# All feed-forward products split, and the variance of a step on POOL

## What was changed

All 15 slots of a trip are split in every round. The operation that makes the variance plus epsilon out of the statistics leaves VectorE's program and stands in POOL's, ahead of the power that reads it, on the same operands. POOL waits for the statistics, makes the variance, then waits for its own result. The early variances, ahead of the loop, stay on VectorE.

```diff
-SPLIT = (0, 1, 2, 4, 5, 6, 7, 9, 10, 11, 12, 14)
+SPLIT = tuple(range(SLOTS))
...
             def f_rstd(n, q):
+                pool.wait_ge(S("stats"), n + 1)
+                carry(pool)
+                pool.tensor_scalar(ve[q][0:R], st[q][0:R, :, 2], 1.0 / D, EPS, ALU.mult, ALU.add).then_inc(S("variance"), 1)
                 rstd(rs[q][0:R], ve[q][0:R], QT, "variance", n + 1, "rstd")
...
             def f_stats(n, q):
                 dve.wait_ge(S("silu_done"), n + 1)
                 quad_stats(q, T[q][0:R], "stats")
-                quad_var(q, "stats", n + 1, "variance")
```

## The computation

```python
xn = _layernorm(x, axis=-1)
x = x + gnn(xn, edge_index, edge_weight) + mix(xn[None])[0]   # 200,000 edges; linear attention, 4 heads
def step(h, _):                       # 30 times
    h = h + 0.01 * jnp.tanh(h)
    h = h * jax.nn.sigmoid(h)
    h = _layernorm(h, ln_w, ln_b)     # rsqrt(var + 1e-5)
    h = jnp.einsum('bsc,dc->bsd', h, W) + b
    return (h, None)
x = x + ffn(_layernorm(x)[None])[0]
```

## Baseline

| | before |
|---|---|
| median of the runs (lowest to highest) | 4587.7 us (4584.03 to 4589.66) |
| profiled execution, its time | 4584.96 us |
| its span | 4583.1 us |
| PE busy | 4130.9 us (90%) |
| DVE busy | 3755.5 us (82%) |
| ACT busy | 3534.3 us (77%) |
| POOL busy | 3229.8 us (70%) |
| POOL norm of one tile, 125x256, mean | 0.560 us |
| POOL power, 125x4, mean | 1.042 us |
| share of TensorE in the chain that ended last | 67% |

### Its profile

The page is one execution under the profiler, slowest core; times in us unless marked ns, Lnnn a source line. Parts: engine busy times, 40 slices in busy tenths (PEclk is TensorE's granted clock), DMA queues, the critical chain, the costliest instruction groups (busy, mean ns, idle before and its releaser), DMA issues.

```text
span 4583.1 us, 94405 instructions
## 1 busy us (share of the span) xinstructions
PE 4130.9 (90%) x28680; PEld 3750.0 (82%) x28680; DVE 3755.5 (82%) x7288; ACT 3534.3 (77%) x5199; POOL 3229.8 (70%) x3713
## 2 busy tenths in 40 slices
PE   0599988999999899999989999998999999888887
PEld 0366667999999799989979999997999998888887
DVE  4477768888888788888878888887888888888887
ACT  3322228888888688888878888887888889888886
POOL 2477757888888688888868888886887885444443
PEclk9799999999999999999999999999999999999999
DMA  6454442222222322222232222223222221100000
GB/s 200 146 146 137 139 118 61 73 71 74 72 73 73 103 72 72 74 72 72 71 105 73 73 72 71 74 73 104 73 73 72 70 74 45 35 1 1 1 1 23
DMA packets 223609, 347.32 MB, mean 76 GB/s; under 512 B 76886, under 2 KB 162107, under 8 KB 223131
## 3 DMA queue, kind: packets, MB, share of 16 engines
q0 software_dynamic: 82496, 224.47, 17.0%
q1 hardware_dynamic: 136598, 112.81, 8.3%
q10 hardware_dynamic: 4037, 3.95, 0.3%
HBM read 304.74 MB, written 36.35 MB: 74 GB/s over the span
## 4 chain that ended last, share of the span: by engine, by line
PE 67%; DVE 15%; issue 6%; SPq 4%; ACT 4%; POOL 2%; DMA 2%; DVEq 0%; ACTq 0%; POOLq 0%
PE MM L1367 35%; PE AGG L1254 13%; PE TR L1359 11%; DVE st L1109 4%; DVE T L1141 4%; PE XB L1266 3%; DVE v_low L1154 3%; PE MM L1290 3%; ACT T L749 3%; SPq L394 2%; POOL gat L531 1%; SPq L386 1%; PE XB L1260 1%; PE MM L1296 1%; DVE sh L1119 1%
## 5 line engine op out<-in xcount | busy, mean ns | idle before, releaser
L531 POOL DMA_INDIRECT gat<-xn_d,src_cur x1700 | 1698.3, 999 | 531.4 <-issue 426.6
L1367 PE MATMUL MM<-w_high,v_high 128*125 128x256 f32 x5040 | 1466.6, 291 | 0.0
L1367 PE MATMUL MM<-w_low,v_high 128*125 128x256 f32 x5040 | 1418.4, 281 | 0.0
L1367 PE MATMUL MM<-w_high,v_low 128*125 128x256 f32 x5040 | 1417.6, 281 | 0.0
L1141 DVE SCALAR_TENSOR_TENSOR T<-T,MM 125x1024 f32<-125x1024 f32 x725 | 884.4, 1220 | 446.4 <-ACT T L749 444.4
L764 ACT ACTIVATE T<-T,sh,rs 125x256 f32<-125x256 f32 x2102 | 1109.2, 592 | 28.4 <-DVE sh L1119 27.5
L1109 DVE BATCH_NORM_STATS2 st<-T 125x6 f32<-125x512 f32 x1500 | 989.4, 701 | 35.9 <-issue 34.9
L496 POOL TENSOR_TENSOR rs<-ve,minus_half 125x4 f32<-125x4 f32 x755 | 786.4, 1042 | 237.9 <-DVE ve L1114 226.8
L1359 PE MATMUL TR<-ident,T 125*128 125x125 f32 x6040 | 785.8, 273 | 182.7 <-DVE v_low L1154 131.8
L1367 PEld LDWEIGHTS MM<-w_high,v_high 128*125 128x125 f32 x5040 | 941.0, 187 | 0.0
L1367 PEld LDWEIGHTS MM<-w_low,v_high 128*125 128x125 f32 x5040 | 938.4, 186 | 0.0
(11 more groups left out here) (176 smaller groups left out, 2941.3 us busy)
## 6 DMA issues: line engine op xcount, KB each, us to landing
gat<-xn_d,src_cur POOLq DMA_INDIRECT x1700, 2.8
k_x<-xn_d SPq DMA_DIRECT2D x100, 125.0 KB
g_u<-gen_d SPq DMA_DIRECT2D x100, 125.0 KB
g_x<-in_x SPq DMA_DIRECT2D x100, 125.0 KB
out_rows<-x_cur SPq DMA_DIRECT2D x25, 500.0 KB
a_x<-in_x SPq DMA_DIRECT2D x24, 512.0 KB, 5.6
xn_d<-a_n SPq DMA_DIRECT2D x24, 512.0 KB, 4.0
x_n<-xn_d SPq DMA_DIRECT2D x80, 125.0 KB
```

Source lines behind the costliest of these rows:

```text
L531: pool.indirect_dma_start(gat[c][:], None, xn_d, bass.IndirectOffsetOnAxis(ap=src_cur[e][:, c:c + 1], axis=0)).then_inc(S(f"gathered{c}"), 16)
L1367: last = mm(MM[b][0:R, t // 2, t % 2 * D:(t % 2 + 1) * D], rows_, w, start=k == 0, stop=k == len(products) - 1)
```

## On the chip

The kernel now needs 1.7% more time.

The changed kernel took 4666.7 us (4664.35 to 4671.31), the kernel before 4588.6 us beside it: the ratio is 1.0173, with a 95% interval of 1.0162 to 1.0184, or 78 us slower. The forecast was 4533 us. The profiled execution of the changed kernel took 4674.78 us.

The account below looks back on a forecast made before the run. TensorE was taken as the limit while gathering, with POOL becoming second. Of 96 us from splits 50 were counted, plus 15 us in the last trips, less 10: about 55 us off, 4533 us, range 4475 to 4590.

Parts of the forecast that it names:

- POOL's room: Gathering rounds: POOL's 4.85 us per quad plus 0.3 us gives 5.15 us, close to TensorE's 5.32 less 0.16.
- A term that was mis-sized: POOL's variance in the gathering part, estimated at 0.3 us per quad with the wait of the power behind it.
- The splits: Splitting three more quads per trip takes 0.8 us of TensorE from each of 120 quads, 96 us; 50 counted.
- The last round: Last trips, without gathers: the subtraction starts sooner, 0.1 us per quad, 15 us over 150 quads.
- a longer way from statistics to shift: Ten us given back in the forecast for the longer way from statistics to shift.
- The way to the other side: POOL's variance costs 0.6 us; POOL sets 5.45 us per quad for 600 gathering quads, about 4650 us; chance of slower 0.14.

Follow-up runs that it names:

- the spare operation: One more POOL operation on spare data behind the power, against the kernel with all products split and variance on VectorE: 5093.5 us awaited, 4647.7 us not awaited.

## Looking back

### Why the prediction was wrong

- **The main cause.** The kernel took 4666.7 us and not 4533 us because POOL, not TensorE, sets the pace once it also makes the variance in the rounds with gathers. With all products split and the variance left on VectorE the kernel took 4521.2 us. With the variance on POOL only in the last round it took 4503.7 us, and with it on POOL in all rounds 4666.7 us: 163 us for 600 slots in which POOL also issues gathers, 0.27 us each.
- **The step that failed: POOL's room.** The prediction put POOL at 4.85 us of work a slot plus 0.3 us, and set the 5.15 us beside TensorE's slot of 5.32 us less 0.16. That compares unlike things. The 4.85 us were POOL's busy time and issue gaps; the 5.32 us were the length of a slot, in which POOL also stood still in other ways. Besides its wait for the variance these came to 42 us per 1,000 us, 0.22 us a slot: 18.0 us of waiting for the shift, 14.5 of them in one wait at a change of rounds, and shorter waits and gaps. The room that POOL's own waits showed was in the same trace: 47 us of waiting for the variance per 1,000 us, 0.25 us a slot. Without that wait a slot was 5.07 us for POOL.
- **A term that was mis-sized.** The variance was put at 0.3 us with the wait of the power; it took 0.36 us between the norm and the power. POOL's norm of a tile also grew from 0.56 to 0.62 us. Together 5.07 + 0.36 + 0.06 = 5.49 us, which is the slot that was measured.
- **The splits: a real saving, but none of it kept.** Splitting the last products was forecast to save 96 us of TensorE, of which about half would be kept. By themselves the splits made the kernel 67 us faster. With the variance on POOL they gave none: the kernel with that move and without the added splits took 4664.6 us, the one with both 4666.7 us. A saving on TensorE can't be kept once another engine is the slower one.
- **The last round: right.** 15 us were forecast from a shorter path on VectorE where there are no gathers, 0.1 us a quad. With the variance on POOL in that round only, the kernel was 17.5 us faster than with the splits alone, and TensorE's wait for the low part fell from 0.64 to 0.53 us a slot. In the changed kernel the last round went from 669.1 to 657.2 us. A loss of 10 us for a longer way from statistics to shift was also forecast and wasn't seen there.
- **The way to the other side** was named, with 5.45 us a slot and 4650 us, if POOL's variance cost 0.6 us. It cost 0.36 us, and a slot took 5.49 us. That rival has the right limit, but that its time is so near is luck: its price was 0.24 us too high, and the 4.85 us that it started from 0.22 us too low.
- **Latency is the smaller part at most.** With all products split, an operation on POOL that feeds nothing and isn't awaited in its own slot took the kernel from 4521.2 to 4647.7 us, 126.5 us of loss with the variance still on VectorE. The variance on POOL cost 163 us in the rounds with gathers. Some 36 us are left. With the variance on POOL and its power of 1.04 us replaced by a multiplication of 0.22 us, POOL took nearly as little time from the end of its norm to the next gather as with the splits alone (1.28 and 1.22 us), and the rounds with gathers still took 38 us more. So about that much comes with the variance's place and not with POOL's time. Whether it is the later shift, the order of POOL's work or operations of VectorE drawn out stays open; no run separated these.

### What to carry to other kernels

Before giving an engine one more small operation, take its room from its waits on others, per step, in the stage in question, and not from its busy share: POOL was busy for 80% of a slot and had 0.25 us to spare in 5.32 us. A change of two parts is worth splitting on paper: here one part gained 67 us, and the other cost more than that and took the first one's gain away. Where an engine's load differs by stage, the same move can be right in one (17.5 us gained without gathers) and wrong in another (163 us lost with them).

### What the runs showed of the hardware

- The gap in front of a gather depends on what runs before it. Behind a power of 1.04 us the gather started after a gap of 0.20 us; behind a multiplication of 0.22 us after 0.60 us; behind an operation of 0.20 us that POOL itself awaited, after 0.98 us. A reading that fits is that POOL prepares the gather while earlier work still runs, and that waiting for its own result stops this; no run shows the preparation itself. With the wait the spare operation cost 572 us, without it 126.5 us.
- A gather took 1.00 us of POOL itself, 1,700 times, or 1,700.6 us in all, the largest load of that engine. The Trainium skill, page "DMA: Bandwidth & Descriptors", section "SWDGE vs HWDGE vs iDMA", says that descriptors of transfers issued from this engine are computed in software on it; the 1.00 us of each gather agrees.
- POOL's operation on 125x4 values took 0.20 us; around it POOL had 0.16 us of gaps. The same kind of operation on 125x256 values, 64 times as many, took 0.55 us, so what the small one costs is nearly all independent of its size. VectorE's two operations on 125x4 values took 0.15 and 0.17 us at their shortest.
- As POOL had more to do, operations of VectorE that hadn't changed became longer: making one selection matrix took 354 ns in the mean before and 418 ns after, in 2000 to 3000 us. Over the whole execution the shortest time (328 and 326 ns) and the median (339 and 341 ns) hardly moved, and the longest rose from 848 to 1259 ns. The spare operation on POOL, which changes nothing on VectorE, took the mean from 349 ns with the splits alone to 403 ns. The Trainium skill, page "SBUF — State Buffer", section "SBUF: two separate sides", says that VectorE and GpSimd (POOL) share a port pair, which one of them holds for a whole instruction while the other is blocked, if VectorE's instruction is in a mode that uses both ports, or reads two inputs from SBUF while the one on GpSimd reads SBUF too. Some instructions drawn out and the shortest unchanged agree with that; no run here shows that this is the cause.
